# A graph layer by sorted edge lists: periods of eight lists with two gathered ones in place of periods of five with one

**Profile.** One profiled execution on the slowest core, in us unless ns is written; L12 is line 12 of the kernel. 1 busy time (PEld: TensorE's weight loads), 2 busy tenths in 40 slices (PEclk: granted clock), 3 DMA queues, 4 the chain that ended last, 5 costly groups with the idle time before them and its releaser, 6 DMA issues.

```text
span 6111.1 us, 122858 instructions
## 1 busy us (share of the span) xinstructions
PE 4633.7 (76%) x34429; PEld 4265.7 (70%) x34429; DVE 4374.7 (72%) x9761; ACT 1886.3 (31%) x4234; POOL 4042.5 (66%) x3897
## 2 busy tenths in 40 slices
PE   0000000039879999999999999999999999999998
PEld 0000000012329999999999999999999999999997
DVE  4999958964536677776767777677777767777774
ACT  3434313211112333333333333333333333333333
POOL 0688888840007777777777777777777777777773
PEclk9999999568979999999999999999999999999998
DMA  4222232232327777777777777777777777777773
GB/s 126 81 70 70 73 121 93 74 95 47 69 53 231 208 221 215 209 200 210 202 210 199 211 211 223 215 201 209 203 209 202 209 203 214 221 212 214 200 212 101
DMA packets 670486, 1030.78 MB, mean 169 GB/s; under 512 B 152542, under 2 KB 476636, under 8 KB 667651
## 3 DMA queue, kind: packets, MB, share of 16 engines
q1 hardware_dynamic: 493038, 773.86, 40.3%
q0 software_dynamic: 120000, 194.80, 15.3%
q10 hardware_dynamic: 56728, 53.73, 3.6%
HBM read 956.20 MB, written 63.21 MB: 167 GB/s over the span
## 4 chain that ended last, share of the span: by engine, by line
PE 70%; DVE 10%; issue 4%; ACT 3%; POOL 2%; ACTq 1%; DMA 1%; DVEq 0%; POOLq 0%
PE bank L741 27%; PE bank L758 16%; PE bank L725 10%; PE bank L692 4%; PE bank L700 3%; DVE area L1311 3%; PE bank L800 3%; POOL area L643 2%; PE bank L787 2%; DVE area L1310 1%; DVE area L1320 1%; DVE area L1318 1%; PE bank L780 1%; PE bank L779 1%; DVE area L1486 1%
## 5 line engine op out<-in xcount | busy, mean ns | idle before, releaser
L643 POOL DMA_INDIRECT area<-in_edge_attr,idx_b x3125 | 3072.7, 983 | 1110.4 <-issue 884.1
L1486 DVE TENSOR_SCALAR area<-bank,rel_t,alp_t 128x224 f32<-128x224 f32 (+1 forms) x3125 | 1301.0, 482 | 754.0 <-PE bank L758 746.8
L741 PE MATMUL bank<-area 128*128 128x128 f32 x15400 | 1823.2, 277 | 1.0 <-DMA area<-h_d 0.2
L741 PEld LDWEIGHTS bank<-area 128*128 128x128 f32 x15400 | 1774.4, 193 | 3.9 <-issue 3.4
L758 PE MATMUL bank<-area 128*128 128x224 f32 (+1 forms) x6250 | 1184.7, 337 | 0.0
L628 POOL DMA_INDIRECT area<-h_d,src_st x625 | 933.2, 1493 | 367.9 <-issue 190.2
L758 PEld LDWEIGHTS bank<-area 128*128 128x128 f32 x6250 | 1057.9, 191 | 5.9
L1465 DVE TENSOR_SCALAR area<-area,win_p 128x640 f32<-128x640 f32 (+1 forms) x1500 | 720.7, 535 | 249.7 <-PE bank L741 243.8
L725 PE MATMUL bank<-area 128*97 128x128 f32 x6250 | 798.5, 275 | 68.0 <-issue 44.8
L667 PE MATMUL bank<-ident,area 125*128 125x125 f32 x25 | 6.1, 414 | 1063.0 <-DVE area L1358 1062.6
L725 PEld LDWEIGHTS bank<-area 128*97 128x97 f32 x6250 | 726.0, 167 | 76.0 <-issue 70.5
(11 more groups left out here) (162 smaller groups left out, 4556.7 us busy)
## 6 DMA issues: line engine op xcount, KB each, us to landing
area<-h_d SPq DMA_DIRECT2D x2300, 192.0 KB
area<-rows_d SPq DMA_DIRECT2D x500, 320.0 KB
area<-h_d SPq DMA_DIRECT2D x200, 256.0 KB
area<-in_edge_attr,idx_b POOLq DMA_INDIRECT x3125
gat_d<-area SPq DMA_DIRECT2D x125, 320.0 KB, 2.4
area<-gat_d SPq DMA_DIRECT2D x125, 320.0 KB
area<-sorted ACTq DMA_DIRECT2D x400, 50.0 KB, 2.1
area<-h_d,src_st POOLq DMA_INDIRECT x625, 3.1
```

The lines of the kernel that those rows point to most:

```text
L643: gp.indirect_dma_start(ring[:, j, 0:FE], None, edge_attr_96[:, :], bass.IndirectOffsetOnAxis(ap=idx_b[b][:, j:j + 1], axis=0)).then_inc(s ...
L741: last = nc.tensor.matmul(GB[half][:, kk * P:(kk + 1) * P], ohs[q % 2][:, at:at + P], hwin[q][:, at_win(q, k) + c, :], start=c == 0, stop= ...
L1486: last = nc.vector.tensor_scalar(ohd[par][:, k, 0:wide], IO[:, 0:wide], rel_t[b][:, j:j + 1], alp_t[b][:, j:j + 1], ALU.is_equal, ALU.mult)
```

**Old kernel.**

- time before, median of 3: 6115.93 us (6114.23 to 6117.9)
- the profiled execution: its own time, its span: 6112.85 us, 6111.1 us
- TensorE matmuls busy: 4633.7 us (76%)
- VectorE busy: 4374.7 us (72%)
- GpSimd busy: 4042.5 us (66%)
- ScalarE busy: 1886.3 us (31%)
- chain that ended last: TensorE 70%, VectorE 10%
- mean granted TensorE clock: 0.959

**Computes.**

```python
h = relu(layernorm(x))
alp = tbl[edge_type] + tbl[edge_type with its two halves swapped]     # one coefficient per edge
x = x + segment_sum((h @ weight)[src] * alp, dst, 12500) + bias       # first layer
h = relu(layernorm(x))
agg = segment_mean(edge_attr, src, 12500)                             # 96 numbers per edge, by SOURCE
z = relu(concat(h, agg) @ W1 + b1) @ W2 + b2
z = z * sigmoid(z @ Wa + ba)
out = x + relu(concat(h, z) @ W3 + b3) @ W4 + b4
```

**Modification.** The order of the lists becomes the string `PAT = "PPPPSPPS"` (P picked, S gathered), repeated. Of 125 lists 94 are picked and 31 gathered; before, with four picked and one gathered, 100 and 25. All semaphore counts, the pairing, the loads and the flushes of the sums are taken from the string; the loop's body is eight lists in place of ten. The copies that regroup lists into pairs, and those that store the sorted parts, are one for each place in the period, so they are more in number and move fewer lists each. The last five lists are PPPPS, as before.

```diff
-    NV = NS // Q
-    NST, NPK = NV, 4 * NV
+    PAT = "PPPPSPPS"
+    PER = len(PAT)
+    PICKED = [r for r in range(PER) if PAT[r] == "P"]
+    STAGED = [r for r in range(PER) if PAT[r] == "S"]
+    NPP, NSP = len(PICKED), len(STAGED)
+    UNITS = NPP // 2 + NSP
+    times = lambda r: len(range(r, NS, PER))
+    NPK, NST = sum(times(r) for r in PICKED), sum(times(r) for r in STAGED)
+    MINE = [(PICKED if PAT[r] == "P" else STAGED).index(r) for r in range(PER)]
+    HEAD = [PAT[r] == "S" or MINE[r] % 2 == 0 for r in range(PER)]
...
+    BODY = PER * (1 + PER % 2)
...
-            load_five(0, first=True)
-            with sp.Fori(1, NV) as v:
-                load_five(v)
+            load_period(0, first=True)
+            with sp.Fori(1, NS // PER) as v:
+                load_period(v)
+            load_period(NS // PER, lists=NS % PER)
...
             def scatter(s, q, par, r, v):
-                if q == 0 and r in (0, 2, 4):
-                    pe.wait_ge(s_aflush, v * 3 + r // 2 + 1)
+                if q == 0 and HEAD[r]:
+                    pe.wait_ge(s_aflush, v * UNITS + BEFORE[r] + 1)
...
-                wide = W if r == 4 else W2
+                wide = W if PAT[r] == "S" else W2
...
-                            act.dma_start(akey[0][r:NS:Q, at_h * HALF:(at_h + 1) * HALF],
-                                          key[0][l:NS:Q, h * HALF:(h + 1) * HALF]).then_inc(s_pair, 16)
+                            act.dma_start(akey[0][r:NS:PER, at_h * HALF:(at_h + 1) * HALF],
+                                          key[0][l:upto(l, r):PER, h * HALF:(h + 1) * HALF]).then_inc(s_pair, 16)
...
-                        for r in range(4):
-                            act.dma_start(srt[h][r:NPK:4, :], srt8[h][r:NS:Q, :]).then_inc(s_srtst, 16)
+                        for r in PICKED:
+                            act.dma_start(srt[h][MINE[r]:NPK:NPP, :], srt8[h][r:NS:PER, :]).then_inc(s_srtst, 16)
...
-                for s in range(10):
-                    superblock(s, s, s // Q, s >= 3)
-                with pe.Fori(1, NS // 10) as u:
-                    for i in range(10):
-                        superblock(u * 10 + i, i, u * 2 + i // Q, True)
-                for s in range(NS - Q, NS):
-                    superblock(s, s % 10, s // Q, True)
+                for s in range(BODY):
+                    superblock(s, s, s // PER, s >= 3)
+                with pe.Fori(1, NS // BODY) as u:
+                    for i in range(BODY):
+                        superblock(u * BODY + i, i, u * (BODY // PER) + i // PER, True)
+                for s in range(NS - NS % BODY, NS):
+                    superblock(s, s % BODY, s // PER, True)
```

More of the change, by code:

```diff
@@ L85, in gnn_program @@
     EPS = 1e-5
-    NV = NS // Q
-    NST, NPK = NV, 4 * NV
+    PAT = "PPPPSPPS"
[8 more added lines that the diff above has]
+    HEAD = [PAT[r] == "S" or MINE[r] % 2 == 0 for r in range(PER)]
+    BEFORE = [sum(PAT[x] == "S" or MINE[x] % 2 == 1 for x in range(r)) for r in range(PER)]
+    RUNS = [(r, len(PAT[r:].split("S")[0])) for r in PICKED if r == 0 or PAT[r - 1] == "S"]
+    BODY = PER * (1 + PER % 2)
+    assert NPP % 2 == 0 and PAT[:NS % PER].count("P") % 2 == 0 and BODY >= 5
     HALF = SB // 2
@@ L187, in gnn_program @@
         general = sb("general", [1, 1], i32)
-        kept = sb("kept", [P, 2 * NS * J + 2 * NST * J + 2 * NPK * J])
+        KEPT = 2 * NS * J + 2 * NST * J + 2 * NPK * J
+        kept = sb("kept", [P, KEPT])
         id_f = kept[:, 0:NS * J]
@@ L456, in places @@
             return bass.AP(area, bases[b] + start, [[NA, NS]] + dims)
-        PAIRING = [(0, (0, 1), 0), (1, (0, 1), 1), (2, (2, 3), 0), (3, (2, 3), 1), (4, (2, 3), 1)]
+        PAIRING = []
+        for r in range(PER):
+            at = r if PAT[r] == "P" else r - 1
+            at -= MINE[at] % 2
+            PAIRING.append((r, (at, at + 1), 1 if PAT[r] == "S" else r - at))
+        upto = lambda l, r: l + PER * (times(r) - 1) + 1
+        N_SRTST = 2 + 4 * NPP
+        HW = [16 * sum(Q if c == "P" else 1 for c in PAT[:r]) for r in range(PER)]
+        HW_PER = 16 * (NPP * Q + NSP)
         def packed(dims):
@@ L491, in _ @@
             three = lambda t: t.rearrange("p (s j) -> p s j", j=J)
-            staged = lambda a: bass.AP(a.tensor, 4 * SB, [[J, P], [Q * SB, NST], [1, J]])
-            sp.dma_start(three(src_st[:, :]), staged(src)).then_inc(s_srct, 16)
+            staged = lambda a, r: bass.AP(a.tensor, r * SB, [[J, P], [PER * SB, times(r)], [1, J]])
+            for r in STAGED:
+                sp.dma_start(three(src_st[:, :])[:, MINE[r]:NST:NSP, :], staged(src, r)).then_inc(s_srct, 16)
             with nc.allow_non_contiguous_dma(reason="one index per list"):
-                for r in range(Q):
-                    sp.dma_start(pair0_i[r:NS:Q, :], bass.AP(dst.tensor, (0, 0, 2, 2, 4)[r] * SB,
-                                                              [[Q * SB, NV], [1, 1]])).then_inc(s_base, 16)
+                for r in range(PER):
+                    first = r if HEAD[r] else r - 1
+                    sp.dma_start(pair0_i[r:NS:PER, :], bass.AP(dst.tensor, first * SB, [[PER * SB, times(r)], [1, 1]])
+                                 ).then_inc(s_base, 16)
             sp.wait_ge(s_swap, 48)
@@ L516, in _ @@
                 sp.dma_start(fb[2 * T:E], fa[2 * T:E]).then_inc(s_lhst, 16)
-            sp.dma_start(three(dst_st_i), staged(dst)).then_inc(s_dstt, 16)
+            for r in STAGED:
+                sp.dma_start(three(dst_st_i)[:, MINE[r]:NST:NSP, :], staged(dst, r)).then_inc(s_dstt, 16)
             stage_v = gat_d.rearrange("(i q p k) f -> i q p k f", q=Q, k=Q, p=P)
@@ L531, in _, with load_gat @@
             sp.wait_ge(s_run0, 1)
[L532 to L542, removed]
+            sp.wait_ge(s_srtst, 16 * N_SRTST)
+            for r, n in RUNS:
+                sp.dma_start(first_row.rearrange("p (v j) -> p v j", j=NPP * J)[:, 0:times(r), MINE[r] * J:(MINE[r] + n) * J],
+                             bass.AP(first_d, r * J, [[0, 1], [PER * J, times(r)], [1, n * J]])).then_inc(s_srtst, 16)
+            sp.wait_ge(s_srtst, 16 * (N_SRTST + len(RUNS)))
+            hw = lambda v, r: v * HW_PER + HW[r]
+            def load_gat(v, r, q):
+                sp.wait_ge(s_gmm, v * (NPP * Q * 2) + 2 * (MINE[r - 1] * Q + q + 1) + 4)
                 sp.nop(nofuse=True)
-                sp.wait_ge(s_hw[q], hw(v, 4))
-                sp.dma_start(hwin[q][:, 0:Q, :],
-                             stage_v[ds(v, 1), q, :, :, :].rearrange("o p k f -> (o p) k f")).then_inc(s_hw[q], 16)
+                sp.wait_ge(s_hw[q], hw(v, r))
+                sp.dma_start(hwin[q][:, 0:Q, :], stage_v[ds(v * NSP + MINE[r], 1), q, :, :, :].rearrange(
+                    "o p k f -> (o p) k f")).then_inc(s_hw[q], 16)
             def load_row(s, n, q, first=False):
@@ L557, in load_windows @@
             def load_windows(v, r, q, first=False):
-                if r == 0 and not first:
-                    sp.wait_ge(s_amm, v * (Q * Q) + q + 1)
+                if PAT[r - 1] == "S" and not first:
+                    sp.wait_ge(s_amm, v * (PER * Q) + r * Q + q + 1)
                 elif not first:
-                    sp.wait_ge(s_gmm, v * (8 * Q) + 2 * ((r - 1) * Q + q + 1) + 4)
+                    sp.wait_ge(s_gmm, v * (NPP * Q * 2) + 2 * ((MINE[r] - 1) * Q + q + 1) + 4)
                 if not first:
@@ L570, in load_windows, with load_period @@
                                  h_d[ds(at, c * P), :].rearrange("(p c) f -> p c f", c=c)).then_inc(s_hw[q], 16)
-            def load_five(v, first=False):
-                for r in range(4):
+            def load_period(v, lists=PER, first=False):
+                for r in range(lists):
                     for q in range(Q):
[L575 to L578, removed]
-            load_five(0, first=True)
-            with sp.Fori(1, NV) as v:
-                load_five(v)
+                        if PAT[r] == "P":
+                            load_row(v * PER + r, v * NPP + MINE[r], q, first=first and r == 0)
+                            load_windows(v, r, q, first=first and r == 0)
+                        else:
+                            load_gat(v, r, q)
+            load_period(0, first=True)
+            with sp.Fori(1, NS // PER) as v:
+                load_period(v)
+            load_period(NS // PER, lists=NS % PER)
             for q in range(Q):
-                sp.wait_ge(s_hw[q], NV * HW5)
+                sp.wait_ge(s_hw[q], 16 * (NPK * Q + NST))
                 sp.wait_ge(s_row[q], 16 * NPK)
@@ L617, in _ @@
             gp.wait_ge(s_hst, 16 * 7)
-            gp.wait_ge(s_srct, 16)
+            gp.wait_ge(s_srct, 16 * NSP)
             gp.nop(nofuse=True)
@@ L727, in window_b @@
                 last.then_inc(s_bmm, 1)
[L729 removed]
             def pick(v, r, q):
[L732 to L733 removed]
+                g = (v * NPP + MINE[r]) * Q + q
+                pe.wait_ge(s_hw[q], v * HW_PER + HW[r] + 16 * Q)
```

(109 more changed lines are left out.)

28 lines of the change are left out of this document (14 added, 14 removed).

**Effect.** The kernel now needs 2.3% less time.

The changed kernel takes 5977.52 us (median of 4, 5971.18 to 5980.16) against 6115.65 us for the kernel before: a ratio of 0.9772, 95% interval 0.9755 to 0.9789, or 138 us less. The forecast was 6025 us with a range from 5985 us: the direction was right, the gain was half as large again as forecast.

The account below looks back on a forecast made before the run. The prediction took TensorE and GpSimd's gathers to share the limit in the loop. It summed 6116 - 80 (loop) - 26 (coefficient batch) + 15 (regrouping copies) = 6025 us, range 5985 to 6070.

Parts of the forecast that it names:

- less TensorE work in the loop: Loop over lists: six picked lists become gathered ones, removing 6 x (37.2 - 17.2) = 120 us of TensorE work.
- gathered lists with too short a lead: Loop: gathers become the equal or longer side, so about 40 of the 120 us return as waits; gain about 80.
- the preparation: Ahead of the loop: 26 us less for coefficient batches, 15 us more for regrouping copies.
- The coefficient batches: Coefficient stage, on the chain ahead of the loop: 16 batches for 17, so one of 25.6 us goes.
- The regrouping copies: ScalarE's queue, ahead of the loop: more and smaller copies cost 15 us, allowed as a guess.
- The staging of six more lists: GpSimd ahead of the loop: 44.9 us each, 270 us more, hidden in 514.1 us of idle time.
- The way to a slower time: Extra staging lengthens each of 16 coefficient batches by 10 us, loop gains only 40: about 6225 us; slower has chance 0.06.

**Why the prediction missed.**

**The main cause of the gain is what the prediction said: less TensorE work in the loop.** It put 120 us on six picked lists turned into gathered ones. The traces give 37.2 us for a picked list and 17.3 us for a gathered one without a loss, so 6 x 19.9 = 119 us; when 109 us of matmuls whose results nobody uses were put into the gathered lists of the changed kernel, 102 us came back into the time, some 68 of them as matmuls and 34 as longer waits where TensorE's loop jumps back. The loop as a whole became 84 us shorter, of 138 in all; forecast were 80. That these two are so near is luck in part, since what the forecast took off came mostly for another reason.

**The 40 us that it took off for gathered lists with too short a lead were 35 us, mostly for another reason.** The prediction read the 4.69 us of idle time ahead of one list as part of a gathered list, and expected more such waits because GpSimd would be late. It was the jump back of TensorE's loop, at which a load of instructions lies inside each wait: 6.6 us with the slower matmuls behind it, every tenth list before and every eighth after, so three jumps more, 20 us. The gathers cost 7 us at one list near the start; some 8 us are not assigned. Still the gathers of GpSimd, 32.5 us a list, are right behind. With TensorE's loop unrolled twice the time hardly moved (5971 us) and the waits for gathered rows rose from 13.4 to 60.8 us, 26 of them at the five jumps that were left; with a fifth of the gathers left out the time fell by 20.6 us; with both it fell by 60 us, to 5918 us. A wait that profiles show as one cause can hide a second one of the same length.

**The step that failed is the preparation: forecast 11 us shorter, measured 52.** This is 41 of the 47 us by which the time was missed. Of three stages in it two were terms of the sum, and both were wrong; the third was put at nothing.

- *The coefficient batches*: forecast 26 us less for one batch of seventeen, measured 58. The prediction counted batches, each at the price of a full one, and not what was in them. Before, 25 gathered and 100 picked lists left a batch of one and a batch of four lists, which ran at a granted clock of 0.55 and 0.54 and lost about 17 and 15 us; 31 and 94 lists leave batches of seven and six, at 1.00. With those two batches run over all 128 rows, the kernel before alone fell from 6117 to 6082 us.
- *The regrouping copies*: forecast 15 us more, because there are more of them; measured 18 us less in that stage, with 8 us more around it, the reason of which stays open. Before, a copy had 25 rows, and at most 6 rows were in flight at once, counted in the packet records of the trace; now it has 16 or 15, and up to 15 were. The copies did not move their rows faster (40.1 us before, 39.0 after); they no longer stood behind the store of the keys ahead of them, and started 1.6 us after it in place of 16.1. Cut into 16 and 9 rows, the copies of the kernel before gave 15 us of that stage and 11 us of its time. The Trainium skill, page "DMA: Bandwidth & Descriptors", section "Why a DMA increments its semaphore by 16 and not by 1", states that a copy is spread over the largest number of engines up to 16 that divides the slowest dimension of both its sides; by that rule 25 rows use five, 16 use sixteen and 15 use fifteen. The counts in the trace, 6 and 15 at most, are near it.
- *Loading the coefficients back*: not in the sum; it became 16 us longer, a cost of the same kind. The load has a row for each picked list. With 100 rows mostly 10 of them were in flight at a time, with 94 rows mostly 2. DMA share in 40 slices of the stretch that holds the load, the kernel before (1799 to 1814 us):

```profile
DMA  8200000009036698999999929194548988620000
```

and the changed one (1733 to 1762 us), most of it at a tenth or less:

```profile
DMA  0129999201010101010101011111111010111100
```

By the same rule of the Trainium skill 100 rows use ten engines and 94 rows two, which agrees with the counts. That a load cut into 80 and 14 rows gives the 16 us back was not tried.

**What held.** The staging of six more lists stayed hidden: forecast 270 us more of GpSimd's 514.1 us of idle time, and 241.2 us of it were left. The way to a slower time, longer coefficient batches beside that staging, did not come: full batches took 24.7 to 26.4 us in both kernels.

**What to carry to other kernels.**

When a change alters how many pieces there are, look first at the last, short piece and at the row counts: two short batches, the copies of 25 rows and a load of 94 rows moved the time by 32, 18 and 16 us here, and the forecast left out the first and the last and had the other with the wrong sign. The one batch that it counted gave its 26 us. Before an idle stretch is put down to the work beside it, see at which iterations it appears; one that comes each time the loop jumps back belongs to the loop. Where removing one wait moves nothing, remove it together with the next candidate before either is ruled out. When work is put back to price it, see where the time comes back: a third of it came here as longer waits of another kind.

**What the runs showed of the hardware.**

- TensorE's granted clock stood at 0.54 to 0.55, near its lower level of 1.2 GHz, in stretches in which it was busy 95% of the time with matmuls over 16 or 64 of 128 rows; the same matmuls over 128 rows ran at 1.00 and took half as long (28 sums: 21.3 us before, 10.8 us in the full batches).
- A jump back of TensorE's loop of eight lists costs 3.7 to 5.1 us of idle time, and the first matmuls behind it are slow, 6.6 us in all. The Trainium skill, page "Runtime: NRT & Kernel Launch", section "Instruction fetch mechanics", says that a taken branch whose target isn't held any more makes the engine wait for a fetch of its instructions. The traces agree: a 16 KB packet of the queue that loads instructions lies inside each of the 13 waits, TensorE goes on 1.7 to 2.0 us after it, and with the loop unrolled to sixteen lists, eight jumps fewer, that queue moved 286 packets in place of 302.
- A load of 94 rows of 12800 bytes kept mostly two packets in flight and took 25.3 us from its issue to its last packet; one of 100 such rows kept mostly ten, and took 8.9 us.
